# Selective scan with a ternary feed-forward: the softplus combined in PSUM by VectorE, five state buffers, and the scan's inputs prepared and loaded in other slots

## The edit

The pass `w_z` = 1 + e and the logarithm are now written by ScalarE into the PSUM bank that held z, and the tile `w_z` is gone. VectorE takes over both combinations from GpSimd: `less_v` forms (w - 1) - t and `dt_of` subtracts it from the logarithm; one ScalarE pass (w - 1) falls away. VectorE's `positive` moves from place 1 to 2 and from 2 to 3 of its slots. There are five state buffers in the place of four. `u_stack` is loaded by tiles of 128 rows, three DMAs each, and TensorE waits for each tile by itself; its save is issued by ScalarE. B's parts are peeled in slots 4 and 5, u's in slots 6 to 8, B is saved from slot 5 on. `xnt` takes half of `e_z` in the place of half of `w_z`.

```diff
 LAG = 3
+STATES = 5
@@ -121,7 +122,6 @@
         e_z = sb("e_z", [P, H, LC])
-        w_z = sb("w_z", [P, H, LC])
         dtt = [sb(f"dtt{k}", [P, H, LC]) for k in range(2)]
@@ -131,12 +131,12 @@
         decay = [sb(f"decay{g}", [P, NLS, G, LS]) for g in range(STREAMS)]
-        states = [sb(f"states{k}", [P, G, LS]) for k in range(4)]
+        states = [sb(f"states{k}", [P, G, LS]) for k in range(STATES)]
         past = sb("past", [P, 2, G])
...
         xs = [sb(f"xs{k}", [P, LT, D]) for k in range(2)]
-        xnt = w_z[:, 1].rearrange("p (h l) -> p h l", h=H)
+        xnt = e_z[:, 1].rearrange("p (h l) -> p h l", h=H)
         stats = sb("stats", [P, LT, 6])
@@ -151,14 +151,14 @@
             proj_ps b_ps brest_ps z_ps ut_ps urest_ps xnt_ps ffn_ps
-            proj_ok abs_z exp_z w_ok t_ok v_ok ln_ok q_ok dt_ok u_ok b1_ok b2_ok b3_ok
+            proj_ok abs_z exp_z w_ok t_ok ln_ok q_ok dt_ok u_ok b1_ok b2_ok b3_ok
             aarg_ok afirst_ok decay_ok scan_ok past_ok first_ok carry_ok dbx_ok prod_ok y_ok y_sum0 y_sum1
...
         y_sum = [S["y_sum0"], S["y_sum1"]]
-        u_out, u_in = [sem("u_out0"), sem("u_out1")], [sem("u_in0"), sem("u_in1")]
+        u_out, u_in = [sem("u_out0"), sem("u_out1")], [sem(f"u_in{t}") for t in range(LT)]
         u1_ok, u2_ok, u3_ok = ([sem(f"u{k}_ok0"), sem(f"u{k}_ok1")] for k in (1, 2, 3))
@@ -207,19 +207,16 @@
-            def u_save(c, q):
-                sp.wait_ge(u3_ok[q], c + 1)
-                t0 = c * LT + q * QT
-                sp.dma_start(u_scr[t0:t0 + QT].rearrange("t c p d -> p (t c) d"),
-                             u_parts[q][:].rearrange("p t c d -> p (t c) d")).then_inc(u_out[q], 16)
-            def u_load(c, q):
-                sp.wait_ge(u_out[q], 16 * (c + 1))
-                t0 = c * LT + q * QT
-                src = u_scr[t0:t0 + QT].rearrange("t c (l k) d -> c l t (k d)", l=BL)
-                for p in range(PAIRS):
-                    sp.dma_start(u_stack[c % 2][p * BL:(p + 1) * BL, q * (NBL // 2):(q + 1) * (NBL // 2), :]
-                                 .rearrange("p (t k) d -> p t (k d)", t=QT), src[UPART[p]]).then_inc(u_in[q], 16)
+            def u_load(c, t):
+                if t % QT == 0:
+                    sp.wait_ge(u_out[t // QT], 16 * (c + 1))
+                for part in range(PARTS):
+                    first, copies = UPART.index(part), UPART.count(part)
+                    src = u_scr[c * LT + t, part].rearrange("(l k) d -> l (k d)", l=BL).unsqueeze(0)
+                    sp.dma_start(u_stack[c % 2][first * BL:(first + copies) * BL, t * (LS // BL):(t + 1) * (LS // BL), :]
+                                 .rearrange("p k d -> p (k d)"),
+                                 src.to_broadcast([copies, BL, LS // BL * D])).then_inc(u_in[t], 16)
@@ -237,23 +234,23 @@
                     c_load(i, 1, 2, "prod_ok", unit(prev, UPC + 1) + 1 if exists(prev) else None)
-                if s == 6 and exists(nxt):
+                if s == 5 and exists(nxt):
                     b_save(nxt)
...
                     c_load(nxt, 0, 0, "prod_ok", unit(i, 5) + 1)
-                if s == 9 and exists(nxt):
-                    u_save(nxt, 0)
-                    u_save(nxt, 1)
-                    u_load(nxt, 0)
+                if s == 8 and exists(nxt):
+                    for t in range(QT):
+                        u_load(nxt, t)
                 if s == 9 and exists(i - 2):
...
                     c_load(nxt, 0, 2, "prod_ok", None)
-                    u_load(nxt, 1)
+                    for t in range(QT, LT):
+                        u_load(nxt, t)
                 if s == 13 and exists(nxt):
@@ -286,10 +283,8 @@
             b_load(0)
-            u_save(0, 0)
-            u_save(0, 1)
-            u_load(0, 0)
-            u_load(0, 1)
+            for t in range(LT):
+                u_load(0, t)
             for ls in range(2, NLS):
@@ -310,21 +305,6 @@
-            def minus_err(c, h):
-                n = 2 * c + h
-                pool.wait_ge(S["v_ok"], n + 1)
-                pool.wait_ge(S["t_ok"], n + 1)
-                d = dtt[c % 2][:, h, :]
-                nc.gpsimd.tensor_tensor(d, d, e_z[:, h, :], ALU.subtract).then_inc(S["q_ok"], 1)
-            def dt_of(c, h):
-                n = 2 * c + h
-                pool.wait_ge(S["ln_ok"], n + 1)
-                pool.wait_ge(S["q_ok"], n + 1)
-                d = dtt[c % 2][:, h, :]
-                nc.gpsimd.tensor_tensor(d, d, w_z[:, h, :], ALU.add).then_inc(S["dt_ok"], 1)
             def u_of(c, h):
@@ -342,12 +322,8 @@
             def prep(c, k):
-                if k in (1, 4):
-                    minus_err(c, k // 4)
-                if k in (2, 5):
-                    dt_of(c, k // 5)
-                if k in (3, 6):
-                    u_of(c, k // 6)
+                if k in (3, 5):
+                    u_of(c, (k - 3) // 2)
                 if k == 7:
...
@@ -428,24 +404,21 @@
                 if c:
-                    act.wait_ge(S["q_ok"], n - 1)
+                    act.wait_ge(S["w_ok"], n - 1)
+                if h and c >= 3:
+                    act.wait_ge(S["ffn_ps"], 2 * (c - 3) + 2)
                 nc.scalar.activation(e_z[:, h, :], misc[h][:], ACT.Abs).then_inc(S["abs_z"], 1)
...
                 nc.scalar.activation(e_z[:, h, :], e_z[:, h, :], ACT.Exp, scale=-1.0).then_inc(S["exp_z"], 1)
-                if c:
-                    act.wait_ge(S["dt_ok"], n - 1)
-                if h and c >= 3:
-                    act.wait_ge(S["ffn_ps"], 2 * (c - 3) + 2)
-                act.wait_ge(S["exp_z"], n + 1)
-                nc.scalar.activation(w_z[:, h, :], e_z[:, h, :], ACT.Identity, bias=1.0).then_inc(S["w_ok"], 1)
-            def log_z(c, h):
-                n = 2 * c + h
-                act.wait_ge(S["w_ok"], n + 1)
-                act.wait_ge(S["t_ok"], n + 1)
-                nc.scalar.activation(e_z[:, h, :], w_z[:, h, :], ACT.Identity, bias=-1.0).then_inc(S["v_ok"], 1)
-                nc.scalar.activation(w_z[:, h, :], w_z[:, h, :], ACT.Ln).then_inc(S["ln_ok"], 1)
+            def w_of(c, h):
+                act.wait_ge(S["t_ok"], 2 * c + h + 1)
+                nc.scalar.activation(misc[h][:], e_z[:, h, :], ACT.Identity, bias=1.0).then_inc(S["w_ok"], 1)
+            def ln_of(c, h):
+                act.wait_ge(S["q_ok"], 2 * c + h + 1)
+                nc.scalar.activation(misc[h][:], misc[h][:], ACT.Ln).then_inc(S["ln_ok"], 1)
@@ -457,6 +430,12 @@
                                      ACT.Copy).then_inc(done, 1)
+            def u_save(c, q):
+                act.wait_ge(u3_ok[q], c + 1)
+                t0 = c * LT + q * QT
+                act.dma_start(u_scr[t0:t0 + QT].rearrange("t c p d -> p (t c) d"),
+                              u_parts[q][:].rearrange("p t c d -> p (t c) d")).then_inc(u_out[q], 16)
@@ -477,30 +456,34 @@
                     exp_z(c, 0)
-                if k == 1:
-                    log_z(c, 0)
+                if k in (1, 3):
+                    w_of(c, k // 3)
+                if k in (2, 4):
+                    ln_of(c, k // 4)
                 if k == 2:
                     exp_z(c, 1)
-                if k == 3:
+                if k == 4:
                     b_part(c, 0, "b_ps", c + 1, "b1_ok")
-                    log_z(c, 1)
+                if k == 5:
+                    b_part(c, 2, "brest_ps", 2 * c + 2, "b3_ok")
+                if k == 7:
+                    for q in range(2):
+                        u_part(c, q, 0, S["ut_ps"], 2 * c + q + 1, u1_ok[q])
+                if k == 8:
+                    act.wait_ge(S["aarg_ok"], c + 1)
+                    nc.scalar.activation(a_first[c % 2][:], a_first[c % 2][:], ACT.Exp).then_inc(S["afirst_ok"], 1)
+            def prep_end(c, k):
                 if k == 4:
                     b_part(c, 1, "brest_ps", 2 * c + 1, "b2_ok")
-                if k == 5:
-                    b_part(c, 2, "brest_ps", 2 * c + 2, "b3_ok")
+                if k == 7:
+                    for q in range(2):
+                        u_part(c, q, 1, S["urest_ps"], 4 * c + q + 1, u2_ok[q])
                 if k == 8:
                     for q in range(2):
-                        u_part(c, q, 0, S["ut_ps"], 2 * c + q + 1, u1_ok[q])
-                    act.wait_ge(S["aarg_ok"], c + 1)
-                    nc.scalar.activation(a_first[c % 2][:], a_first[c % 2][:], ACT.Exp).then_inc(S["afirst_ok"], 1)
-            def prep_end(c, k):
-                if k == 8:
+                        u_part(c, q, 2, S["urest_ps"], 4 * c + q + 3, u3_ok[q])
                     for q in range(2):
-                        u_part(c, q, 1, S["urest_ps"], 4 * c + q + 1, u2_ok[q])
-                if k == 9:
-                    for q in range(2):
-                        u_part(c, q, 2, S["urest_ps"], 4 * c + q + 3, u3_ok[q])
+                        u_save(c, q)
@@ -523,7 +506,7 @@
                 else:
-                    act.wait_ge(S["dt_ok"], 2 * min(c + 3, NCH))
```

(91 more changed lines are left out.)

## The program it belongs to

```python
N, RANK = 16, 64                         # x is (4, 2048, 256)
def attn(x):
    proj = x @ x_proj_w.T + x_proj_b
    dt_r, Bm, C = split(proj, [RANK, RANK + N], axis=-1)
    dt = softplus(dt_r @ dt_proj_w.T + dt_proj_b)
    A = -exp(A_log)
    dA = exp(einsum('bld,dn->bldn', dt, A))
    dBX = (dt * x)[..., None] * Bm[:, :, None, :]
    # log-step scan over l: state[l] = dA[l] * state[l-1] + dBX[l]
    return einsum('bldn,bln->bld', state, C)

def ffn(x):                              # weight to -1, 0, 1 by 0.7 * mean(|w|), times alpha
    return einsum('bsd,od->bso', x, ternary(weight) * alpha) + bias

x = layernorm(x + attn(x))
x = layernorm(x + ffn(x))
```

## The kernel as it stood

| | before |
|---|---|
| time, median of 3 runs | 941.02 us (939.42 to 942.92) |
| profiled execution | 938.4 us, span 936.6 us |
| TensorE busy (matmuls) | 725.6 us, 77% |
| VectorE busy | 730.1 us, 78% |
| ScalarE busy | 594.3 us, 63% |
| GpSimd busy | 805.9 us, 86% |
| granted TensorE clock, mean | 0.931 |
| DMA | 144.86 MB, mean 155 GB/s |

### Profiler output for the unedited kernel

One profiled execution on the slowest core, in us unless ns is written; L12 is line 12 of the kernel. 1 busy time (PEld: TensorE's weight loads), 2 busy tenths in 40 slices (PEclk: granted clock), 3 DMA queues, 4 the chain that ended last, 5 costly groups with the idle time before them and its releaser, 6 DMA issues. The chain is left out here.

```text
span 936.6 us, 19707 instructions
## 1 busy us (share of the span) xinstructions
PE 725.6 (77%) x7170; PEld 604.2 (65%) x7170; DVE 730.1 (78%) x886; ACT 594.3 (63%) x1141; POOL 805.9 (86%) x808
## 2 busy tenths in 40 slices
PE   3357689697887969788696978879696977969685
PEld 1156577576766757676676767667575866757663
DVE  5048788888787878878787787878889887879982
ACT  4555666667675666767566676756667776665623
POOL 1159898999989899998989999898999999899881
PEclk8559999998999989999998999989999999999997
DMA  2595939495684929377492947749294875829301
GB/s 65 116 204 117 241 88 196 111 206 155 130 251 108 258 46 244 121 169 210 102 255 65 218 137 165 216 105 254 59 224 135 199 183 124 232 65 233 133 1 45
DMA packets 157059, 144.86 MB, mean 155 GB/s; under 512 B 85986, under 2 KB 128292, under 8 KB 156964
## 3 DMA queue, kind: packets, MB, share of 16 engines
q1 hardware_dynamic: 156964, 143.62, 62.3%
HBM read 119.98 MB, written 23.59 MB: 153 GB/s over the span
## 5 line engine op out<-in xcount | busy, mean ns | idle before, releaser
L596 DVE TENSOR_TENSOR_SCAN states<-decay,dbx 128x1024 f32<-128x1024 f32 x256 | 583.8, 2283 | 83.8 <-PE dbx L739 32.3
L404 POOL TENSOR_TENSOR states<-states,c_all 128x1024 f32<-128x1024 f32 x256 | 604.0, 2360 | 21.5 <-DVE states L596 1.6
L739 PE MATMUL dbx<-b_diag,u_stack 128*128 128x64 bf16 x4096 | 292.5, 255 | 109.8 <-DVE states L596 86.1
L739 PEld LDWEIGHTS dbx<-b_diag,u_stack 128*128 128x128 bf16 x4096 | 258.4, 127 | 165.2 <-DVE states L596 105.7
L422 ACT ACTIVATE decay<-dtt,a_neg 128x508 f32<-128x508 f32 x512 | 333.8, 706 | 0.0
L754 PE MATMUL y<-ident,states 128*128 128x128 f32 x2048 | 288.9, 287 | 9.1 <-DVE xs L618 9.0
L754 PEld LDWEIGHTS y<-ident,states 128*128 128x128 f32 x2048 | 242.1, 151 | 10.8 <-issue 10.1
L518 ACT ACTIVATE xs<-xs,shift,rstd 128x256 f32<-128x256 f32 x128 | 69.6, 591 | 49.0 <-POOL shift L362 48.9
L583 DVE TENSOR_TENSOR dbx<-dbx,past 128x8 f32<-128x8 f32 x240 | 39.1, 163 | 67.0 <-POOL past L376 33.5
L458 ACT ACTIVATE u_parts<-misc 128x512 bf16<-128x512 f32 x96 | 51.7, 584 | 52.5 <-PE misc L817 52.4
L376 POOL TENSOR_TENSOR past<-a_first,states 128x8 f32<-128x8 f32 x192 | 41.3, 215 | 42.2 <-DVE states L596 41.9
(11 more groups left out here) (62 smaller groups left out, 496.1 us busy)
## 6 DMA issues: line engine op xcount, KB each, us to landing
c_all<-c_scr SPq DMA_DIRECT2D x128, 512.0 KB, 8.3
u_stack<-u_scr SPq DMA_DIRECT2D x256, 128.0 KB, 7.2
u_scr<-u_parts SPq DMA_DIRECT2D x32, 384.0 KB, 3.7
xt<-in_x_t SPq DMA_DIRECT2D x16, 512.0 KB, 13.5
xs<-in_x SPq DMA_DIRECT2D x16, 512.0 KB, 12.6
out_y<-xs SPq DMA_DIRECT2D x16, 512.0 KB, 7.0
b_diag<-b_scr SPq DMA_DIRECT2D x256, 8.0 KB
b_scr<-b_parts SPq DMA_DIRECT2D x64, 32.0 KB, 1.9
```

The source lines that it names most:

```text
L404: nc.gpsimd.tensor_tensor(hs[:], hs[:], c_all[:, g // H, ls], ALU.mult).then_inc(S["prod_ok"], 1)
L596: nc.vector.tensor_tensor_scan(out=states[n % 4][:].rearrange("p g l -> p (g l)"), data0=decay[g][:, ls].rearrange("p g l -> p (g l)"), da ...
L739: last = nc.tensor.matmul(dbx[n % 2][:, b, :, k::LS // BL].rearrange("p g l -> p l g"), u_stack[c % 2][:, blk, h * P:(h + 1) * P], b_diag[ ...
```

## Forecast, written ahead of the run

GpSimd and hand-overs among GpSimd, VectorE and TensorE were taken as the bound, with VectorE fullest after the change; 941 - 32 - 8 - 2 + 4 = 903 us, given as 904 us, range 886 to 924.

## On the chip

The kernel now needs 29.6% more time.

The changed kernel took 1219.82 us (median of 4 runs, 1216.08 to 1222.97) against 940.26 us for the kernel before (four runs, three of which are those with the median of 941.02 us): 1.2965 times, with a 95% interval of 1.2912 to 1.3019. The forecast was 904 us, faster.

What follows compares the result with a forecast made beforehand.

Steps and rivals of the forecast that it cites:

- Loads of u by tile: First chunk: loading u by tile, together with shorter operations, was to save perhaps 2 us.
- bound the steady part together with the hand-overs: Steady part: GpSimd, busy 50.4 us a chunk, and hand-overs between it, VectorE and TensorE were said to set the 54.6 us period.
- 81.4 us were to move off it: GpSimd's 128x512 subtractions and additions: taking them off was to free 81.4 us in all, 5.1 us per chunk.
- 43.8 us of work: VectorE: 64 passes over PSUM at 684 ns were to add about 43.8 us, 2.7 us per chunk.
- The waits for `past` and the transposes: VectorE's waits, 5.7 us for past and 3.8 us for transposes in about two chunks; 4.7 us per chunk was to be removed.
- The fifth buffer: State buffers: a fifth was to take most of VectorE's 3.8 us wait, in about two chunks, for transposes freeing a buffer.
- the wait for the exponential: VectorE's 25.1 us wait for ScalarE's exponential: placing the first combination later was to take about a third, 8 us.
- The waits for `dbx`: VectorE's waits for TensorE's dbx where u's parts are peeled, 4.2 us in about two chunks, were to stay as they are.
- New exchanges: Between ScalarE and VectorE: new hand-overs might give back a few us, entered as 4 us in the sum.
- 32 + 8 - 4: Terms: 32 us net over 16 chunks from VectorE, 8 us from the exponential's wait, less 4 us for new ScalarE-VectorE exchanges.
- The way to the slow side: VectorE waiting about 1 us at four new places per chunk, 64 us against 42 gained, about 961 us; slower: 0.06.

## Review

### Why the prediction was wrong

**The main cause.** The new loads of `u_stack` make the kernel slow: 1219.82 us against 940.26 us, where 904 us was forecast. Their source has the copies, 3, 3 or 2, as its outermost dimension, and a DMA ran on as many engines as that dimension has steps: the trace records 11 semaphore additions for the three loads of a tile (8 engines and one more for each load) where a load of 16 rows has 16. With the loads split into one DMA for each copy and nothing else altered, the changed kernel took 876.58 us; with these loads alone put into the kernel before, that took 1269.13 us. An outermost dimension of 3 or 2 without any repeated reading, kept by padding the scratch, took 1221.8 us, and the same padding with one block a DMA 878.47 us. The additions of the `xs` loads queued behind show the engines at work: in the changed kernel thirteen of an `xs` load's sixteen additions came from 563.7 to 564.4 us, the next at 566.6, and the last two at 576.9 and 578.8 us, where VectorE's wait ended. With eight copies outermost, eight of the sixteen came late, by 7 us and more in all but the last load; with one DMA for each copy all sixteen came within 2.6 us of each other. The Trainium skill, "DMA: Bandwidth & Descriptors", section "Why a DMA increments its semaphore by 16 and not by 1", states the rule: the number of engines is the largest one up to 16 that divides the slowest dimension of both sides, and the issuing sequencer itself writes what is missing to 16. By that rule the trace agrees: 3, 3 and 2, and the one extra addition for each load. That page of the Trainium skill also states that such a DMA goes to the lowest-numbered engines. No run here shows the engines' numbers; that it is the same few engines every time fits the additions of `xs`.

**What three engines cost, in size.** A copy of a tile is 64 KB, and twelve loads a chunk put up to 12 x 64 KB = 768 KB on one engine. How fast an engine is, the stretch 574 to 576 us of the kernel after shows, in which the sixteen engines were fully busy (after the five compute engines stand the granted clock, the DMA share and the GB/s):

```profile
564.00:566.00 2.00, 0.00 (x0) 0.00 (x0) 0.00 (x0) 0.00 (x0) 0.00 (x0) 0.50 0.19 75
...
574.00:576.00 2.00, 0.00 (x0) 0.00 (x0) 0.00 (x0) 0.00 (x0) 0.00 (x0) 0.50 1.00 348
```

That is 21.8 KB a microsecond for each engine and makes 35 us a chunk, as an estimate. All other traffic is about 30 us a chunk for each engine, also an estimate (62.3% of 936.6 us over 16 chunks is 36.5 us, less some 6 us for `u_stack` spread over all). 65 us on the fullest DMA engines, of a measured period of 72.9 us, is more than the 48.0 us a chunk of the busiest compute engine (TensorE, 768.1 us over 16): these few DMA engines had become the bound, as far as the estimate goes. It also fits the order of the late additions: if the three loads of a tile share their engines, two of these carry 192 KB a tile and the third 128 KB, 256 KB less a chunk, 12 us by the same rate, and the last two additions came 10.3 and 12.2 us after the third-to-last. With eight copies outermost, on eight engines, the kernel took 985.74 us, between the two.

**How it reached the engines that compute.** VectorE waited 312.9 us for `xs`, TensorE 196.7 us for `u_stack`. The wait for `xs` is the larger though its load was not changed: it is queued behind the loads of `u_stack`. In the chunk looked at it was issued 1.2 us after VectorE wanted it, and landed 20.2 us after that. TensorE's mean granted clock fell from 0.931 to 0.802 of full speed; in that stall, with TensorE idle, it stood at 0.50 (1.2 GHz) from 564 us on. It came back to 0.923 with one DMA for each copy, so it follows the stalls; how much the lower clock adds to them was not measured by itself.

**Step by step.**

- Loads of u by tile were given one term, a gain of perhaps 2 us in the first chunk, and nothing for the other fifteen. This step failed, and it alone turned the sign. The prediction gave no term to the duration of these loads, or of what is queued behind them, and so took it as unchanged. In the first chunk VectorE's wait did fall by 2.4 us (32.3 to 29.9), but over the run the loads cost 333.6 us against the loads as they were before (1219.82 less 886.22), and 343 us against one DMA for each copy (1219.82 less 876.58).
- GpSimd was said to bound the steady part together with the hand-overs, and 81.4 us were to move off it. Its busy time fell by 78.6 us, and with one DMA for each copy VectorE was fuller than it (760.0 against 727.9 us), as foreseen. That GpSimd had been the bound fits this, but no run shows it by itself.
- VectorE was to gain 43.8 us of work: the two passes measured 21.8 and 21.7 us, 43.5 us in all. VectorE's busy time rose only 29.9 us with one DMA for each copy (730.1 to 760.0); the profile's total counts stretches in which two instructions overlap once.
- The waits for `past` and the transposes, 75 us in the run by the prediction, were to go. They did, but they were somewhat smaller: 33.5 us to 0.5 and 31.4 us to none, 64.4 us together. The fifth buffer, to which the second was given, did take away a wait (22.9 us come back with four buffers), but only 4.6 us of time (881.13 against 876.58, with intervals that overlap), since with four buffers other waits shrank.
- Of the wait for the exponential a third was to go, 8 us; it was 18.7 us (25.1 to 6.4). The waits for `dbx` were left as they are; the one inside the stream fell by 13.3 us (31.5 to 18.2) and the one of the first chunk by 8.5 us (32.3 to 23.8) with one DMA for each copy. New exchanges were to give back 4 us; VectorE waited 4.0 us at the two new passes, and 10.7 us more than before for decays and `xs`.
- Together these terms were under-sized. Without the loads the prediction gives the rest of the change 32 + 8 - 4 = 36 us. With the loads as they were before it measured 54.0 us (940.26 less 886.22), and 63.7 us with loads by tile and one DMA for each copy. In that last kernel VectorE's idle time fell from 206.5 us (936.6 less 730.1) to 115.7 us, 90.8 us; less 29.9 us of work that makes 60.9 us, the difference of the two spans.
- The way to the slow side that was named, VectorE waiting about 1 us at each new hand-over, 64 us in all, was not what happened: those waits are 4.0 us in the whole run.
- Two sums are slightly off: the terms add up to 903 us where 904 us is forecast, and 941 + 64 - 42 is 963 us where 961 us is given. Neither matters beside the loads.

What stays open: how the 54.0 us divide between the softplus on VectorE and the other slots for peeling and saving; no run separated them.

### What to carry to other kernels

Read the outermost dimension of both sides of every DMA in a diff, as it stands after contiguous dimensions have run together, and keep it a multiple of 16: 3 or 2 copies outermost cost 343 us here, and blocks of 16 rows, or 48 rows in one piece, did not. Fewer and larger DMAs are better only when they keep all engines: 12 loads a chunk of 48 or 32 rows in one piece took 862.47 us, 32 loads of 16 rows 876.58 us, and 12 loads with the copies outermost 1219.82 us. When landings are late while the mean DMA share is low and flat, count the semaphore additions of the loads in the queue before looking for traffic, and look at when the additions of the waited-for load come: if a few of the sixteen are late, look for another load on those engines.

### What the runs showed of the hardware that was not expected

- A zero step in a source need not be slow: the loads of `c_all` read the same rows for all 128 partitions, 512 KB in 6.4 us from issue to landing in the kernel with one DMA for each copy.
- Slow loads hold up the sequencer that issues them: in the changed kernel the six loads of a half chunk took 12.20 us to issue, and over the run one took up to 4.6 us. With one DMA for each copy the sixteen loads of a half chunk, on all engines, took 7.38 and 8.49 us.
- Three blocks that follow one another without a gap in the scratch ran as one block of 48 rows on 16 engines (48 additions a tile, 862.47 us), while 16 rows of padding between them put the same loads on 3 and 2 engines (11 additions, 1221.8 us).
- Eight engines in the place of sixteen for 23% of the bytes (2 MB of 9 MB a chunk) still cost 109 us over sixteen (985.74 less 876.58).
